# A transformer stack on one core: the first mixture's rows are added inside the attention stage, and the attention loop's body gets another order

## The diff under test

The rows of the first mixture are no longer all added ahead of attention. The read-back has eight buffers (`yl` now lies over the space of the past keys, `wide`) and one semaphore a chunk; chunks 0 to 2 are read at once, 3 to 7 by events of the prologue. A new event `comb` adds one chunk and takes its statistics on VectorE, and a new event `stat` works out shift and scale of that chunk on GpSimd. Chunks 0 to 2 are added in the prologue, 3 to 6 in the first filling step, 7 in the second. The past keys are placed by ScalarE (copy of the selection rows and masked copies, group by group) in the second filling step, no longer by VectorE; `past_parts` moves to the space of `k1`. The loop's body gets other positions: `FULL_AT` and `ONCE_AT`. The functions `stats_vector` and `stats_scalar`, and the calls of them, go away.

```diff
@@ -661,10 +623,8 @@
     for slot in range(DEPTH):
         sp.wait_ge(*s.at(f"sent_{slot}", MOE_COUNTS[f"sent_{slot}"]))
     back = b.mixed.rearrange("(c j p k) f -> c p j (k f)", c=NCH, j=CT, p=P)
-    for c in range(NCH):
-        if c > 1:
-            sp.wait_ge(*s.at("x_added", c - 1))
-        sp.dma_start(b.yl[:, c % 2, :, :], back[c]).then_inc(s[f"back_{c % 2}"], 16)
+    for c in range(NCH if s.turn == 1 else FIRST_BACK):
+        sp.dma_start(b.yl[:, c, :, :], back[c]).then_inc(s[f"back_{c}"], 16)
 def moe_gpsimd(pool, nc, b, s):
...
@@ -861,30 +821,26 @@
     y_out(NBLK - 1)
     v.wait_ge(*s.at("rt", 4))
-    for c in range(NCH):
-        v.wait_ge(*s.at(f"back_{c % 2}", 16 * (c // 2 + 1)))
-        for k in range(2):
-            if k == 1:
-                v.wait_ge(*s.at("mixed", CT * (c + 1)))
-            for j in range(CT):
-                t = c * CT + j
-                ins = nc.vector.scalar_tensor_tensor(b.x[:, t, :], b.yl[:, c % 2, j, C * k:C * k + C],
-                                                     b.rt[:, 2 + k, t:t + 1], b.x[:, t, :], ALU.mult, ALU.add)
-                if k == 0:
-                    ins.then_inc(s["mixed"], 1)
-        ins.then_inc(s["x_added"], 1)
-        if stats:
-            v.wait_ge(*s.at("x_added", c + 1))
-            for j in range(CT):
-                t = c * CT + j
-                nc.vector.bn_stats(b.bn[:, t, :], b.x[:, t, :]).then_inc(b.bn_done, 1)
-ATT_SEMS = STATS_SEMS + ["xn_ready", "sel_own", "sel_rec", "s_full", "s_hi", "s_free", "st_full", "st_free",
+    for c in range(NCH if s.turn == 1 else 0):
+        combine(v, nc, b, s, c)
+def combine(v, nc, b, s, c):
+    v.wait_ge(*s.at(f"back_{c}", 16))
+    for k in range(2):
+        if k == 1:
+            v.wait_ge(*s.at("mixed", CT * (c + 1)))
+        for j in range(CT):
+            t = c * CT + j
+            ins = nc.vector.scalar_tensor_tensor(b.x[:, t, :], b.yl[:, c, j, C * k:C * k + C],
+                                                 b.rt[:, 2 + k, t:t + 1], b.x[:, t, :], ALU.mult, ALU.add)
+            if k == 0:
+                ins.then_inc(s["mixed"], 1)
+    ins.then_inc(s["x_added"], 1)
...
@@ -904,19 +860,19 @@
 FULL_AT = {
-    "own_max": ((93, 110, 115, 205), (693, 720, 735, 805), (1293, 1375, 1390, 1460), (1893, 1920, 1935, 2005)),
-    "rec_max": ((305, 320, 330, 405, 505, 520, 530, 605), (905, 927, 935, 1005, 1105, 1120, 1130, 1205), (1493, 1520, 1535, 1605, 1705, 1708, 1730, 1805), (2105, 2120, 2135, 2205, 2305, 2320, 2330, 2335)),
+    "own_max": ((105, 110, 115, 205), (705, 720, 735, 805), (1305, 1320, 1335, 1405), (1905, 1920, 1935, 2005)),
+    "rec_max": ((305, 320, 330, 405, 505, 520, 530, 605), (905, 920, 935, 1005, 1105, 1120, 1130, 1205), (1505, 1520, 1535, 1605, 1705, 1720, 1730, 1805), (2105, 2120, 2135, 2205, 2305, 2320, 2330, 2335)),
     "own_turn": (325, 930, 1530, 2130),
     "rec_turn": (730, 1330, 1930, 2360),
-    "save": (340, 590, 745, 955, 1150, 1340, 1555, 1740, 1940, 2165, 2345, 2375),
-    "pv": (310, 510, 710, 910, 1110, 1310, 1510, 1710, 1903, 2110, 2310, 2355),
-    "flip": (105, 525, 780, 1025, 1125, 1380, 1625, 1725, 1980, 2225, 2325, 2425),
-    "place": (940, 1540, 2150, 2460)}
+    "save": (340, 535, 745, 955, 1150, 1340, 1555, 1740, 1940, 2165, 2345, 2375),
+    "pv": (310, 510, 710, 910, 1110, 1310, 1510, 1710, 1910, 2110, 2310, 2355),
+    "flip": (5, 525, 725, 925, 1125, 1325, 1525, 1725, 1925, 2125, 2325, 2370),
+    "place": (940, 1540, 2150, 2380)}
 ONCE_AT = {
     ("norm", "x", 0): 10,
     ("mid", "out", 0): 120,
     ("fin", "ctx", 0): 125,
-    ("prep", "x", 0): 335,
+    ("prep", "x", 0): 130,
     ("fin", "gate", 0): 210,
     ("mid", "rq", 0): 335,
     ("fin", "mix", 0): 610,
...
@@ -929,11 +885,11 @@
     ("route", "logits", 0): 1810,
     ("route", "pick", 0): 1815,
     ("route", "mark", 0): 1820,
-    ("route", "rank", 0): 2085,
-    ("route", "send", 0): 2090,
-    ("own", "ctx", 0): 2352,
+    ("route", "rank", 0): 2140,
+    ("route", "send", 0): 2145,
+    ("own", "ctx", 0): 2340,
     ("prep", "v", 0): 2350,
-    ("route", "sent", 0): 2352}
+    ("route", "sent", 0): 2395}
 def full_order():
...
@@ -1025,6 +981,13 @@
     for g in range(NG - 1):
         side[g + 1, min(3, last_at)] += [("place", kind, g, 0, 0) for kind in placed]
+    if own and not mid:
+        for g in range(NG):
+            side[g, 1] += [("comb", "x", 3 + g, 0, 0), ("stat", "x", 3 + g, 0, 0)]
+    elif own and not rec:
+        side[0, 0] += [("comb", "x", 3 + NG, 0, 0), ("stat", "x", 3 + NG, 0, 0)]
+        for g, at in enumerate(((1, 1), (2, 0), (2, 1), (3, 0))):
+            side[at] += [("place", "past", g, 0, 0)]
     for n, (kind, g, half) in enumerate(pairs):
         for u in range(2):
             if n > 1 and not u:
...
@@ -1149,11 +1112,14 @@
 def run_prologue(k, body):
-    events = [("prep", kind, 0, 0, 0) for kind in ("x", "k", "q")]
-    events += [("past", "k", 0, 0, 0), ("prep", "v", 0, 0, 0), ("past", "v", 0, 0, 0)]
+    events = [("comb", "x", 0, 0, 0), ("stat", "x", 0, 0, 0), ("norm", "first", 0, 0, 0), ("past", "k", 0, 0, 0)]
+    events += [("prep", kind, 0, 0, 0) for kind in ("x", "k", "q")]
+    events += [("back", "x", c, 0, 0) for c in range(FIRST_BACK, NCH)]
+    events += [("comb", "x", 1, 0, 0), ("prep", "v", 0, 0, 0), ("past", "v", 0, 0, 0)]
+    events += [("comb", "x", 2, 0, 0)]
+    events += [("stat", "x", c, 0, 0) for c in (1, 2)]
     events += [("place", kind, g, 0, 0) for g in range(NG) for kind in ("k", "q")]
     events += maxima("next", 0) + [("turn", "next", 0, 0, 0)]
-    events += [("place", "past", g, 0, 0) for g in range(NG)]
     for event in events:
         body(*event, 0)
         count_event(k, event[0], event[1], 0, 0)
...
@@ -1216,7 +1182,7 @@
         elif what == "unit":
             if g == 0 and u == 0:
-                pe.wait_ge(s["sel_own"] if kind == "own" else s["sel_rec"], 1)
+                pe.wait_ge(*((s["sel_own"], 1) if kind == "own" else (s["sel_rec"], NG)))
                 pe.wait_ge(s["st_free"], k.mark["st_start"] + ST_SLOTS)
             elif u == 0:
...
@@ -1325,14 +1291,29 @@
     run_steps(pe, k, body)
-def att_scalar(act, nc, b, s, layer):
+def att_scalar(act, nc, b, s, moe):
     bank = b.banks
-    stats_scalar(act, nc, b, s, layer)
     act.sem_inc(s["st_free"], ST_SLOTS)
     k = Counts()
+    def place_past(g):
+        heads = slice(4 * g, 4 * g + 4)
+        if g == 0:
+            act.wait_ge(s["staged_past"], STAGE_DMAS * 16)
+            act.wait_ge(moe["x_added"], NCH)
+        nc.scalar.copy(b.k_rec[QK:P, heads, :].rearrange("p h (a n) -> p (h a) n", a=PAST),
+                       b.sel[QK:P, NH + 4 * PAST * g:NH + 4 * PAST * (g + 1), None].to_broadcast([32, 4 * PAST, SEQ])
+                       ).then_inc(s["sel_rec"], 1)
+        for h in range(4):
+            ins = nc.scalar.activation(b.k_rec[0:QK, 4 * g + h, :], b.past_parts[:, g, :], ACT.Copy,
+                                       scale=b.headmask[0:QK, h:h + 1])
+        ins.then_inc(s["placed_past"], 1)
     def body(what, kind, g, u, t, e):
-        if what in ("max", "pv", "flip", "keep", "norm", "place", "route"):
+        if what == "place" and kind == "past":
+            place_past(g)
+            return
+        if what in ("max", "pv", "flip", "keep", "norm", "place", "route", "comb", "stat", "back"):
             return
         if what == "save":
...
@@ -1353,8 +1334,6 @@
             q = b.q_rec if kind in ("rec", "rnext") else b.q_own
             nc.scalar.copy(q[QK:P, g, :], bank[QK:P, st, 0:SEQ]).then_inc(s["st_free"], 1)
         elif what == "unit":
-            if k.n.get("unit", 0) == P_SLOTS - 2:
-                act.wait_ge(s["placed_past"], NG)
             act.wait_ge(s["pv_done"], k.at("unit_pair") + 1)
             nc.scalar.activation(b.p[:, k.slot("unit", P_SLOTS), :].rearrange("p (a n) -> p a n", a=2),
                                  bank[:, st:st + 2, :], ACT.Exp, scale=SCALE).then_inc(s["st_free"], 1)
...
@@ -1392,11 +1371,15 @@
     run_steps(act, k, body)
-def att_sync(sp, nc, b, s):
+def att_sync(sp, nc, b, s, moe):
     k = Counts()
     def body(what, kind, g, u, t, e):
+        if what == "back":
+            back = b.mixed.rearrange("(c j p k) f -> c p j (k f)", c=NCH, j=CT, p=P)
+            sp.dma_start(b.yl[:, g, :, :], back[g]).then_inc(moe[f"back_{g}"], 16)
+            return
         if what == "place" or kind not in ("k", "q", "rq"):
             return
         sp.wait_ge(s["s_free"], k.at("s") + 1 + S_SLOTS)
...
@@ -1465,8 +1448,31 @@
             pool.wait_ge(s["t_sent"], ENTRY_SENT * entry + ENTRY_SENT)
             pool.sem_inc(s["t_clear"], 1)
+    def stat(c):
+        n = STATS_OPS * c
+        done = s["a_stat"]
+        tiles = slice(CT * c, CT * c + CT)
+        shift, whole, minus, t, r = (b.ln[:, k, tiles] for k in range(5))
+        pool.wait_ge(s["a_mv"], CT * c + CT)
```

(99 more changed lines are left out.)

## What the kernel has to compute

```python
x = x + 0.5 * L0_ffn(layernorm(x))          # binary weights
x = x + L0_attn(layernorm(x))               # linear attention, 32 heads
x = x + 0.5 * L0_ffn(layernorm(x))
x = x + 0.5 * L1_ffn(layernorm(x))          # mixture, 8 experts, top 2: the first mixture
x = x + L1_attn(layernorm(x), past_states)  # 16 heads, softmax; then attention over 2 past states, gate
x = x + 0.5 * L1_ffn(layernorm(x))          # the second mixture

def L1_ffn(x):                              # the mixture
    topw, sel = top_k(x @ Wr + br, 2); topw = softmax(topw)
    h = gelu(x @ W1[e] + b1[e]); y = h @ W2[e] + b2[e]      # for the experts e chosen
    return sum over the two chosen of topw * y
def L1_attn(h, past):                       # for each entry
    out = softmax(q k^T / sqrt(8)) v @ Wo + bo              # own attention, q, k, v from h
    rctx = mean over 2 past states of softmax(rq rk^T / sqrt(8)) rv   # rq from out
    gate = sigmoid([out, rctx] @ Wg + bg)
    return out * (1 - gate) + rctx * gate
```

## Where the time went without the edit

| | |
|---|---|
| time, median of 3 runs | 1646.55 us (1644.17 to 1646.8) |
| time of the profiled execution | 1649.55 us |
| its span in the trace | 1647.7 us |
| busy: PE / DVE / ACT / POOL | 1403.1 / 1040.0 / 890.7 / 592.1 us |
| share of the chain that ended last | PE 70%, DVE 12%, issue 5%, DMA 5%, ACT 3%, POOL 2% |

### Profiler output for the unedited kernel

The page is one execution under the profiler, slowest core; times in us unless marked ns, Lnnn a source line. Parts: engine busy times, 40 slices in busy tenths (PEclk is TensorE's granted clock), DMA queues, the critical chain, the costliest instruction groups (busy, mean ns, idle before and its releaser), DMA issues.

```text
span 1647.7 us, 33493 instructions
## 1 busy us (share of the span) xinstructions
PE 1403.1 (85%) x9970; PEld 1065.8 (65%) x9970; DVE 1040.0 (63%) x2961; ACT 890.7 (54%) x1551; POOL 592.1 (36%) x1101
## 2 busy tenths in 40 slices
PE   5999999299953679999999999999999998659990
PEld 4788777299952346666666666666666665459990
DVE  4666688422235547778887888887888877532224
ACT  4656656155532336666666666666666656425550
POOL 2443155545532222224422342424332422225551
PEclk9999999599985779999999999999999999879995
DMA  8500001277743111110111011110111000047765
GB/s 283 229 1 1 1 27 39 73 221 227 228 134 115 33 49 49 49 46 16 54 48 54 22 38 48 54 45 16 53 49 54 23 8 24 7 143 222 227 206 155
DMA packets 94846, 138.79 MB, mean 84 GB/s; under 512 B 13956, under 2 KB 71820, under 8 KB 92707
## 3 DMA queue, kind: packets, MB, share of 16 engines
q1 hardware_dynamic: 84050, 120.27, 23.4%
q0 software_dynamic: 9088, 16.88, 2.9%
q10 hardware_dynamic: 1616, 0.53, 0.1%
HBM read 88.66 MB, written 50.79 MB: 85 GB/s over the span
## 4 chain that ended last, share of the span: by engine, by line
PE 70%; DVE 12%; issue 5%; DMA 5%; ACT 3%; POOL 2%; SPq 1%; DVEq 1%; ACTq 0%; POOLq 0%
PE banks L1207 11%; PE banks L1247 10%; PE banks L1232 9%; PE banks L706 8%; PE banks L716 8%; PE banks L271 3%; PE banks L272 3%; DVE m_rec L1533 2%; PE banks L1254 2%; PE banks L1213 2%; DVE m_own L1533 2%; DVE x L871 2%; DMA shared<-mixed 2%; PE banks L1272 1%; POOL sorted L494 1%
## 5 line engine op out<-in xcount | busy, mean ns | idle before, releaser
L1359 ACT ACTIVATE work<-banks 128x1024 f32<-128x1024 f32 x384 | 383.7, 1025 | 131.9 <-PE banks L1232 130.4
L1533 DVE TENSOR_REDUCE m_rec<-banks 128x2 fp32r<-128x512 f32 x512 | 334.8, 684 | 65.7 <-PE banks L1207 65.3
L1500 POOL TENSOR_SCALAR parts<-shared,headmask 96x256 fp32r<-96x256 f32 x256 | 117.6, 474 | 367.0 <-DMA shared<-draft_k 259.0
L745 ACT ACTIVATE work<-banks,work 128x256 f32<-128x256 f32 x312 | 148.0, 474 | 183.2 <-PE banks L706 183.1
L1207 PE MATMUL banks<-wide,q_rec 96*128 96x512 f32 x512 | 226.7, 455 | 5.4 <-DVE m_rec L1533 5.0
L676 POOL DMA_INDIRECT mixed<-shared,row_index x156 | 153.3, 983 | 167.1 <-DVE shared L846 135.1
L716 PEld LDWEIGHTS banks<-work 128*128 128x128 f32 x1248 | 187.2, 191 | 15.7
L1533 DVE TENSOR_REDUCE m_own<-banks 128x2 fp32r<-128x512 f32 x256 | 167.0, 685 | 39.3 <-PE banks L1207 39.2
L1232 PE MATMUL banks<-q_rec,wide 128*128 128x256 f32 x1024 | 180.5, 299 | 10.4 <-ACT w_raw L1385 5.1
L706 PE MATMUL banks<-xn,work 128*128 128x256 f32 x624 | 188.4, 387 | 0.0
L716 PE MATMUL banks<-work 128*128 128x128 f32 x1248 | 188.2, 274 | 0.0
(11 more groups left out here) (290 smaller groups left out, 2385.8 us busy)
## 6 DMA issues: line engine op xcount, KB each, us to landing
work<-in_experts SPq DMA_DIRECT2D x78, 578.0 KB, 4.0
sorted<-shared SPq DMA_DIRECT2D x16, 1032.0 KB, 16.9
xb<-sorted SPq DMA_DIRECT2D x78, 129.0 KB
shared<-mixed SPq DMA_DIRECT2D x16, 512.0 KB, 3.9
shared<-draft_k SPq DMA_DIRECT2D x48, 128.0 KB, 2.6
shared<-draft_q SPq DMA_DIRECT2D x48, 128.0 KB, 2.6
shared<-draft_rq SPq DMA_DIRECT2D x48, 128.0 KB, 2.6
draft_k<-splits SPq DMA_DIRECT2D x16, 256.0 KB, 2.0
```

The lines of the kernel that those rows point to most:

```text
L745: nc.scalar.activation(b.h[:, n % 2, m, :], bank[:, m, 0:SLOTS], ACT.Gelu, bias=b.wb[:, n % DEPTH, 1024 + m:1025 + m]).then_inc(s["z_gelu" ...
L1359: nc.scalar.activation(b.p[:, k.slot("unit", P_SLOTS), :].rearrange("p (a n) -> p a n", a=2), bank[:, st:st + 2, :], ACT.Exp, scale=SCALE) ...
L1500: ins = nc.gpsimd.tensor_scalar(b.k_own[0:QK, 4 * g + h, :], b.k_parts[:, g, 0:SEQ], b.headmask[0:QK, h:h + 1], 1.0, ALU.mult, ALU.mult)
L1533: nc.vector.reduce_max(cols[:, t, at:at + 2 * step:step], src.rearrange("p (a n) -> p a n", a=2), AX.X).then_inc(s["s_free"], 1)
```

## A guess before measuring

VectorE alone was taken to bound the kernel between first mixture and attention, TensorE inside the loop. Head -10, tail -5 and loop +7 summed to -8, about 1638 us, range 1618 to 1660.

## Measured

The kernel needs nearly the same time, 0.29% more.

The changed kernel takes 1648.34 us (median of 20 runs, 1644.39 to 1654.12), the kernel before 1644.28 us (20 runs, 1639.47 to 1649.37). The ratio is 1.0029, 95% interval 1.0018 to 1.004: slower by 4 us, small, but with an interval that lies whole above 1, where 8 us less were forecast.

The account below looks back on a forecast made before the run.

Parts of the forecast that it names:

- The head: From the first mixture to the loop: adding only chunk 0 before entry 0, less work given back, saves about 10 us.
- first entry 21 us earlier: Ahead of attention: entry 0 needs only chunk 0, by estimate 7 us instead of 28.5, which removes 21.
- 4 of it given back by two more chunks: Prologue: two further chunks and their statistics sit ahead of GpSimd's placing of the keys, giving back some 4 us.
- 10 more from VectorE's copies that leave: Masked past-key copies leave VectorE ahead of the first unit, -6 us; the cast ending the first filling step goes, -4.
- 17 given back in the filling steps: Four chunks enter the first filling step, +8 us; past-key work and the last chunk enter the second, +9.
- forecast +4 - 6: Prologue: two further chunks give back 4 us; masked past-key copies leaving VectorE save 6.
- forecast +8 - 4: First filling step: four chunks, about half fitting into idle time, cost 8 us; the cast that goes saves 4.
- forecast +9: Second filling step: work on past keys, at least 11 us, and the last chunk enter, costing 9 us.
- The tail: Second read-back: it no longer waits for buffers, where 4.4 us chain pieces stand between pairs of chunks; -5 us.
- Both together: Head and tail, the forecast without the loop: -10 and -5 us.
- The loop: Loop bodies: flips and maxima fall together, bursts of VectorE work meet three score banks; +0.6 us a body, +7 over 12.
- A slower kernel: Loop: the strongest contrary case, the order costs 2 us a body, 24 in all, about 1656 us; slower 0.26.

## Looking back

### Why the prediction was wrong

The change has two parts, and they were measured apart. **The new order of the loop's body is what made the kernel slower: it costs 18 us.** With the order of before and all the rest of the change the kernel took 1629.9 us, against 1648.3 with it and 1644.3 before; the new order alone in the kernel before took 1662.0. The part that moves the adding of the rows saves 14 us.

- **The head (forecast: first entry 21 us earlier, 4 of it given back by two more chunks, 10 more from VectorE's copies that leave, 17 given back in the filling steps, net -10).** Right in kind and near in size. The first entry was normalised 22.0 us earlier, 6.8 us after the adding began; at the start of the loop 7.8 us were left in the changed kernel and 10.8 with the old order. The prologue behind the first entry took 2.9 us less (forecast +4 - 6), the first filling step 5.6 us more (forecast +8 - 4), the second 11.8 more (forecast +9).
- **The tail (forecast -5).** The pauses between chunks, 5.5 us in all, went as forecast, and the adding took 6.0 us less. The whole of the second mixture with its read-back took 180.7 us for 189.3, -8.6; the other 2.6 us lie ahead of and behind the adding and have no cause shown.
- **Both together** were put at -15 us and measured -14. That this is so close is in part luck: the tail gave more than forecast, and the filling steps took more.
- **The loop (forecast +0.6 us a body, +7 in all).** This is the step that failed. The trace shows 1.0 to 1.1 us a body, 13 us over 12 bodies, and the timed runs 18 us. The forecast took the reason, flips (TensorE's transposes of attention's results, with VectorE's division behind) that fall among maxima (VectorE's passes over banks of score products), and gave it a guessed size, a fifth of TensorE's idle 3.2 us. A body has four groups of six units of score products; the loss is 0.4, 0.4 and 0.5 us in the three groups where flips moved in among maxima, and none in the first. With these six flips put back the three groups gave back 1.0 us a body, so the reason holds for them. Of the 18 us some 5 lie in no body of the traces. By estimate 3 of them go with the granted clock: at the same mean clock, 0.932 to 0.933, five runs of the changed kernel took 1646.4 to 1648.4 us and three with the old order 1630.6 to 1633.6, some 15 apart, while the median clocks of all runs were 0.931 and 0.934. Whether the order itself lowers the clock stays open.
- **What the forecast did not see: the opening of the body.** There GpSimd copies keys in a burst, and VectorE instructions between on-chip tiles stand still until it ends. It also is where TensorE's clock falls. It cost nothing in the new order itself, but it decided what became of a part of the order put back: with the six flips alone put back the three groups won 1.0 us, the opening lost 1.6, and the kernel took 1656.7 us.

How the loss looks in one burst of the changed kernel (timeline, unit 700 of a body):

```profile
671.43 1.45 DVE L1536 TENSOR_REDUCE m_own<-banks 128x2 fp32r<-128x512 f32 x2
...
671.99 0.38 PE L1220 MATMUL banks<-ident,pvs 128*128 128x128 f32 x2
...
672.35 0.47 PE L1173 MATMUL banks<-parts,q_own 96*128 96x512 f32 x1
...
672.80 0.20 DVE L1566 RECIPROCAL inv<-banks 128x8 f32<-128x8 f32 x1
672.94 0.30 PEld L1238 LDWEIGHTS banks<-xT,wq 128*128 128x128 f32 x2 [0.42 <-DVE m_own L1536]
...
673.03 0.22 DVE L1572 TENSOR_TENSOR w_raw<-banks,inv 128x64 f32<-128x64 f32 x1
673.17 0.68 DVE L1536 TENSOR_REDUCE m_own<-banks 128x2 fp32r<-128x512 f32 x1
```

and the same place with the old order:

```profile
670.33 0.60 PE L1238 MATMUL banks<-xT,wq 128*128 128x256 f32 x2
670.82 0.20 PEld L1220 LDWEIGHTS banks<-ident,pvs 128*128 128x128 f32 x2 [0.29 <-DVE m_own L1536]
```

The program gives three banks in turn to score products, flips and projections. In the new order the flip (L1220) takes one between the second and the third maximum, so the projection of q behind it (L1238) waits 0.42 us for the second maximum to end, and starts 2.4 us after the exponential before it (that of 670.53). In the old order it stands ahead of the flip, waits for nothing and starts 1.7 us after that exponential (668.64); there the flip waits. ScalarE takes the projection up before its next exponential, and so the unit lasts 3.77 us, against 3.13 in the old order. The flip's reciprocal and product also take VectorE's turn: the third maximum starts at 673.17, 0.3 us after the second ended. The shorter units beside such a one do not make up for it.

A slower kernel had been put at 2 us a body, 1656 us in all. Half of that in the bodies, 13 us, with the 5 us outside them, was enough to outweigh the 14 us saved.

### What to carry to other kernels

When a change has two parts with opposite signs, price the smaller-looking one first from the rate at which it is paid: here two tables of positions, paid for in 12 bodies, made 18 us. In this pipelined body, with TensorE at 94% and VectorE at 83%, the order of the same work was worth 2% of the body, and its positions had to be moved together: the transpose of the normalised rows, the six flips and the maxima, each put back alone, gained nothing. Compare such kernels at the same granted clock too: in the kernel with the flips put back, seven more falls of the clock than in the changed one were worth some 9 us by estimate, near three quarters of the 12 us that the three groups had won. Taking work off the path at a stage's entry pays only for what it does not push into the stage's first steps (22 us won, 14 given back).

### What the runs showed of the hardware

VectorE instructions that read and write on-chip tiles were held up while GpSimd worked on such tiles. In the changed kernel the normalising of an entry (two instructions) takes 0.6 us in the prologue, the filling steps and the first body of the loop, and 2.6 to 2.8 us from the second body on:

```profile
764.46 2.80 DVE L53 TENSOR_SCALAR xn<-x,ln 128x128 f32 x2
764.60 0.30 PEld L1256 LDWEIGHTS banks<-xT,wo 128*128 128x128 f32 x2 [0.23 <-ACT work L1338]
764.63 0.39 POOL L1503 CAST q_rec<-shared 96x256 fp32r<-96x256 f32 x1
765.00 1.83 POOL L1506 TENSOR_SCALAR parts<-shared,headmask 96x256 fp32r<-96x256 f32 x4
...
767.32 0.44 PE L1242 MATMUL banks<-ident,xn 128*128 128x128 f32 x2 [1.30 <-DVE xn L53]
```

The same held for a sum of two such tiles, 0.28 us in the changed kernel and 2.88 us behind GpSimd in the kernel with the six flips put back, where the sum and not the normalising met the burst (the normalising took 0.6 to 0.7 us there). The order of before was held up too, 1.65 to 1.94 us for the two instructions. The Trainium skill, SBUF — State Buffer, section "Who interferes with whom", states that VectorE's two-port modes (which `tensor_scalar` can take) contend with GpSimd, and its instructions with two SBUF inputs with a GpSimd instruction that reads SBUF, and that the one that comes second "fully blocks". The trace agrees in that the first of the two instructions, 2.47 us long, ends 0.1 us behind the four copies; it waited for a whole row of GpSimd's instructions and not for one. In the first body GpSimd does nothing at that place, and there the instructions were not held up; no run took its copies out of the other bodies.

TensorE's granted clock fell from 2.4 to 1.2 GHz for a short stretch in some bodies of the loop, always 3.7 to 5.4 us behind the first exponential of a body. Bodies with such a drop took 1.1 to 1.5 us longer. What TensorE did ahead of it does not tell these bodies from the others: it was busy 2.40 of 4.00 us at the opening of a body without a drop (first row) and of one with it (second row; the third is the drop):

```profile
871.60:875.60 4.00, 2.40 (x15) 1.47 (x13) 3.82 (x6) 2.71 (x4) 3.98 (x10) 1.00 0.00 0
925.60:929.60 4.00, 2.40 (x14) 1.48 (x13) 3.75 (x6) 2.75 (x4) 4.00 (x10) 1.00 0.00 0
929.60:933.00 3.40, 3.40 (x13) 2.95 (x13) 2.60 (x5) 1.40 (x2) 0.04 (x1) 0.51 0.00 0
```

(Stretches of the changed kernel; the columns are length, busy us of PE, PEld, DVE, ACT and POOL, clock, DMA share, GB/s.)

The profiled executions had 3 to 11 of 12 bodies with a drop. The number varies between executions of one kernel as well, as far as the mean clock tells: 0.927 to 0.935 in the changed kernel's 20 runs, the lowest with 1653.6 and 1654.1 us and the highest with 1644.9 and 1645.2. With the six flips put back, the kernel with 11 drops, it was 0.921 to 0.923 in all four runs, so there the order does lower it.
